# An attention and mixture-of-experts kernel: mixture tiles of 256 rows, the first layer weight-stationary

**Profile.** The page is one execution under the profiler, slowest core; times in us unless marked ns, Lnnn a source line. Parts: engine busy times, 40 slices in busy tenths (PEclk is TensorE's granted clock), DMA queues, the critical chain, the costliest instruction groups (busy, mean ns, idle before and its releaser), DMA issues.

```text
span 770.0 us, 14259 instructions
## 1 busy us (share of the span) xinstructions
PE 584.1 (76%) x3610; PEld 506.0 (66%) x3611; DVE 549.0 (71%) x1237; ACT 284.0 (37%) x553; POOL 361.1 (47%) x372
## 2 busy tenths in 40 slices
PE   6978879889779846766540299999999999999200
PEld 3867778778678735666540188888888888888100
DVE  7569999999999988999658355444444444444395
ACT  2542234335243312213155034344434444443294
POOL 2204555547677776777766612222222222222296
PEclk8988989999897967667765599999999999999755
DMA  8141100011111120111114212222222222221583
GB/s 300 36 94 38 28 29 28 28 28 56 49 55 35 32 77 31 56 56 55 60 47 130 78 50 70 68 68 68 68 68 68 68 68 68 63 67 55 213 327 136
DMA packets 32105, 58.16 MB, mean 76 GB/s; under 512 B 5709, under 2 KB 21224, under 8 KB 31552
## 3 DMA queue, kind: packets, MB, share of 16 engines
q1 hardware_dynamic: 24288, 38.87, 16.1%
q0 software_dynamic: 6480, 17.77, 6.7%
q10 hardware_dynamic: 1296, 1.05, 0.5%
HBM read 32.21 MB, written 23.94 MB: 73 GB/s over the span
## 4 chain that ended last, share of the span: by engine, by line
PE 36%; POOL 19%; issue 19%; DVE 13%; DMA 2%; ACT 1%; DVEq 1%; POOLq 0%; SPq 0%; ACTq 0%
POOL rows_in L791 7%; PE psA L616 4%; PE psA L617 4%; PE psC L616 4%; PE psA L620 4%; PE psC L620 4%; PE psC L617 4%; PE psB L677 4%; POOL wval L662 4%; DVE raw L947 3%; PE psT L677 2%; PE psA L612 2%; POOL w1l L810 2%; DVE wval L662 2%; POOL ln_var L751 2%
## 5 line engine op out<-in xcount | busy, mean ns | idle before, releaser
L551 POOL DMA_INDIRECT rows_back<-ysb,xid x71 | 68.1, 959 | 214.3 <-DVE xid L505 206.4
L1443 PE MATMUL psC<-con,wval 128*128 128x128 f32 x896 | 117.0, 298 | 5.2 <-POOL wval L662 3.6
L1443 PEld LDWEIGHTS psC<-con,wval 128*128 128x128 f32 x896 | 115.5, 214 | 5.4 <-issue 5.3
L486 DVE TENSOR_TENSOR xgl<-psT,xgh 128x256 fp32r<-128x256 f32 x71 | 30.2, 425 | 117.4 <-ACT xgh L434 117.4
L662 POOL TENSOR_TENSOR wval<-fw,V 128x1536 f32<-128x1536 f32 x32 | 95.5, 3004 | 16.7 <-DVE fw L987 13.5
L935 DVE TENSOR_TENSOR prod<-Q,K 128x1792 f32<-128x1792 f32 (+1 forms) x32 | 84.0, 2630 | 0.2
L616 PE MATMUL psC<-w2l,hTh 128*128 x284 | 76.1, 302 | 0.0
L448 ACT ACTIVATE hr<-psA 128x512 f32<-128x512 f32 x71 | 42.5, 599 | 75.6 <-PE psA L620 75.6
L617 PE MATMUL psC<-w2h,hTh 128*128 x284 | 70.0, 280 | 0.0
L616 PE MATMUL psA<-w1l,xgh 128*128 x142 | 69.3, 488 | 0.0
L791 POOL DMA_INDIRECT rows_in<-xr,slots x56 | 56.4, 1006 | 23.7 <-issue 19.2
(11 more groups left out here) (197 smaller groups left out, 1272.5 us busy)
## 6 DMA issues: line engine op xcount, KB each, us to landing
xg<-rows_in SPq DMA_DIRECT2D x71, 129.0 KB, 2.2
yp<-rows_back SPq DMA_DIRECT2D x16, 512.0 KB, 10.0
xs<-in_x SPq DMA_DIRECT2D x4, 1024.0 KB, 11.3
w1r<-in_w SPq DMA_DIRECT2D x8, 512.0 KB, 3.6
w2r<-in_w SPq DMA_DIRECT2D x8, 512.0 KB, 3.9
out_x<-fin SPq DMA_DIRECT2D x8, 512.0 KB, 2.6
rows_in<-fill SPq DMA_DIRECT2D x11, 129.0 KB, 3.4
rows_back<-ysb,xid POOLq DMA_INDIRECT x71, 2.5
```

Source lines behind the costliest of these rows:

```text
L551: nc.gpsimd.indirect_dma_start(rows_back, bass.IndirectOffsetOnAxis(ap=xid[:, k:k + 1], axis=0), ysb[:, k, :], None).then_inc(s_yst[k], 16)
L1443: mm = nc.tensor.matmul(psW[:, (i * C + c) * P:(i * C + c + 1) * P], wval[:, c, w * D + i * P:w * D + (i + 1) * P], ident, start=(w == 0), ...
```

**Starting point.**

| what | value |
|---|---|
| median of three runs | 772.8 us |
| the profiled execution's own time | 771.83 us |
| its span | 770.0 us |
| busy: PE, PEld, DVE | 584.1 (76%), 506.0 (66%), 549.0 (71%) us |
| busy: ACT, POOL | 284.0 (37%), 361.1 (47%) us |
| first transposes of the mixture begin | 438.0 us |
| L551 scatter of a tile's results, POOL, x71 | mean 959 ns |
| L441 high part of the hidden tile, ACT, 128x512, x51 in 440 to 640 us | mean 587 ns |
| L511 low part of the hidden tile, DVE, 128x512, x71 | mean 692 ns |
| L810 low part of the first layer's weights, POOL, 128x1024, x3 in 385 to 446 us | mean 2355 ns |
| `xg<-rows_in` load, 129 KB, x71 | 2.2 us from issue to landing |

**Reference program.**

```python
x = x + layernorm(attention(layernorm(x)))     # windowed attention, 7 wide, 16 heads
z = layernorm(x)
raw_gate = softmax(z @ gate)                   # gate is 256 x 8
mask = one_hot(top_k(raw_gate, 2)).sum(-2)
g = mask * raw_gate
g = g / max(g.sum(-1), 1e-12)
h = relu(z @ W1[e] + b1[e])                    # W1[e] is 256 x 512
y = h @ W2[e] + b2[e]                          # W2[e] is 512 x 256
x = x + layernorm(sum_e g[e] * y[e])
```

**Change tried.** A tile has 256 rows in two blocks, and there are 39 of them. In the first layer the weights are the stationary operand and the transposed rows are streamed, so the hidden tile comes out transposed; its bias is added by ScalarE with the ReLU. The split of the first layer's weights is made anew for each tile, the high part by ScalarE and the low part by GpSimd, into two buffers; the second layer's weights are split ahead of the tiles, where the first layer's were. The buffers of rows, row numbers and results go from four tiles to two.

```diff
-    ROOM = N + P
-    TILES = N * TOPK // P + E - 1
+    BLOCKS = 2
+    TM = BLOCKS * P
+    ROOM = N + TM
+    TILES = N * TOPK // TM + E - 1
...
-        xg = sb(ctx, "xg", [P, 4, RW])
-        xoff = sb(ctx, "xoff", [P, 3])
-        xid = sb(ctx, "xid", [P, 4], I32)
-        xgh = sb(ctx, "xgh", [P, 2, KC, P], F32R)
-        xgl = sb(ctx, "xgl", [P, 2, KC, P], F32R)
-        ysb = sb(ctx, "ysb", [P, 4, D])
-        hr = sb(ctx, "hr", [P, 2, F])
-        hTh = sb(ctx, "hTh", [P, 2, FC, P], F32R)
-        hTl = sb(ctx, "hTl", [P, 2, FC, P], F32R)
+        w1h = sb(ctx, "w1h", [P, 2, EW], F32R)
+        w1l = sb(ctx, "w1l", [P, 2, EW], F32R)
+        xg = sb(ctx, "xg", [P, 2, BLOCKS, RW])
+        xoff = sb(ctx, "xoff", [P, 3, BLOCKS])
+        xid = sb(ctx, "xid", [P, 2, BLOCKS], I32)
+        xgh = sb(ctx, "xgh", [P, 2, KC, TM], F32R)
+        xgl = sb(ctx, "xgl", [P, 2, KC, TM], F32R)
+        ysb = sb(ctx, "ysb", [P, 2, BLOCKS, D])
+        hTh = sb(ctx, "hTh", [P, 2, FC, TM], F32R)
+        hTl = sb(ctx, "hTl", [P, 2, FC, TM], F32R)
+        psH = [[psA[0], psA[1]], [psB[0], psB[1]]]
...
             def load_rows(j, k):
-                need(sp, s_xgp, j - 3)
-                need(sp, s_xid, j - 3)
+                k = k % 2
+                need(sp, s_xgp, j - 1)
+                need(sp, s_xid, j - 1)
                 first = sp.value_load(jobs[0:1, 1, ds(j, 1)], min_val=0,
-                                      max_val=E * ROOM + SPARE - P)
-                sp.dma_start(xg[:, k, :], rows_in[ds(first, P), :]).then_inc(s_xg[k], 16)
+                                      max_val=E * ROOM + SPARE - TM)
+                sp.dma_start(xg[:, k, :, :], blocks(rows_in[ds(first, TM), :])).then_inc(s_xg[k], 16)
...
+            for k in range(2):
+                sp.wait_ge(s_yst[k], 16 * BLOCKS * ((TILES + 1 - k) // 2))
...
         def stage4_act(act):
+            act.wait_ge(s_b1, 16)
+            act.wait_ge(s_jobs, 2)
+
             def rows_high(j, k):
                 act.wait_ge(s_xgp, j + 1)
-                need(act, s_h, j - 1)
+                need(act, s_h, 2 * j - 2)
                 k = k % 2
-                nc.scalar.copy(xgh[:, k, :, :], psT[k][:, 0:D].rearrange("p (c m) -> p c m", c=KC)) \
+                nc.scalar.copy(xgh[:, k, :, :], psT[k][:, :].rearrange("p (c m) -> p c m", c=KC)) \
                   .then_inc(s_xgh, 1)

-            def hidden_high(j, k):
-                act.wait_ge(s_hTp, j + 1)
-                need(act, s_y, j - 1)
+            act.wait_ge(s_wraw[0], 16 * E)
+
+            def tile_weights_high(j, k):
+                e = act.value_load(jobs[0:1, 0, ds(j, 1)], min_val=0, max_val=E - 1)
                 k = k % 2
-                nc.scalar.copy(hTh[:, k, :, :], psB[k][:, :].rearrange("p (c m) -> p c m", c=FC)) \
-                  .then_inc(s_hTh, 1)
-
-            def relu(j, k):
-                act.wait_ge(s_h, j + 1)
-                need(act, s_hTp, j - 1)
+                need(act, s_h, 2 * j - 2)
+                need(act, s_tl, j - 1)
+                nc.scalar.copy(w1h[:, k, :], w1r[:, ds(e * EW, EW)]).then_inc(s_th, 1)
+
+            def hidden_parts(j, k):
+                e = act.value_load(jobs[0:1, 0, ds(j, 1)], min_val=0, max_val=E - 1)
                 k = k % 2
-                nc.scalar.activation(hr[:, k, :], psA[k][:, 0:F], ACT.Relu).then_inc(s_hr, 1)
-
-            run_steps(act, TILES, [(0, rows_high), (2, hidden_high), (1, relu)], 4)
+                for n in range(2):
+                    act.wait_ge(s_h, 2 * j + n + 1)
+                    need(act, s_hTl, 2 * j + n - 1)
+                    for f in (2 * n, 2 * n + 1):
+                        at = (f % 2) * TM
+                        mv = nc.scalar.activation(hr[n][:, f % 2, :], psH[k][n][:, at:at + TM], ACT.Relu,
+                                                  bias=b1T[:, ds(e * FC + f, 1)])
+                    mv.then_inc(s_hr, 1)
+                    act.wait_ge(s_hr, 2 * j + n + 1)
+                    need(act, s_y, j - 1)
+                    nc.scalar.copy(hTh[:, k, 2 * n:2 * n + 2, :], hr[n]) \
+                      .then_inc(s_hTh, 1)
+
+            run_steps(act, TILES, [(0, tile_weights_high), (0, rows_high), (1, hidden_parts)], 4)
...
             def number(j, k):


-                v.wait_ge(s_xg[k], 4 * (j - k) + 16)
+                k = k % 2
+                v.wait_ge(s_xg[k], 8 * (j - k) + 16)
                 need(v, s_xid, j)
-                w = xg[:, k, D + 1:D + 2]
-                nc.vector.tensor_tensor(xoff[:, 0:1], w, mark[:, ds(j, 1)],
+                w = xg[:, k, :, D + 1]
+                each = lambda a: a.to_broadcast([P, BLOCKS])
+                nc.vector.tensor_tensor(xoff[:, 0, :], w, each(mark[:, ds(j, 1)]),
                                         ALU.not_equal).then_inc(s_xoff, 1)
-                nc.vector.scalar_tensor_tensor(xoff[:, 1:2], w, 0.0, past[:, ds(j, 1)], ALU.is_equal,
-                                               ALU.mult).then_inc(s_xoff, 1)
+                nc.vector.scalar_tensor_tensor(xoff[:, 1, :], w, 0.0, past[:, ds(j * BLOCKS, BLOCKS)],
+                                               ALU.is_equal, ALU.mult).then_inc(s_xoff, 1)
                 apart(v, (s_xoff, 3 * j + 2))
-                nc.vector.scalar_tensor_tensor(xoff[:, 2:3], xoff[:, 0:1], float(N), xoff[:, 1:2],
+                nc.vector.scalar_tensor_tensor(xoff[:, 2, :], xoff[:, 0, :], float(N), xoff[:, 1, :],
                                                ALU.mult, ALU.add).then_inc(s_xoff, 1)
                 apart(v, (s_xoff, 3 * j + 3),
-                      (s_yst[k], 4 * (j - k)))
-                nc.vector.tensor_tensor(xid[:, k:k + 1], xoff[:, 2:3], xg[:, k, D:D + 1],
+                      (s_yst[k], 8 * BLOCKS * (j - k)))
+                nc.vector.tensor_tensor(xid[:, k, :], xoff[:, 2, :], xg[:, k, :, D],
                                         ALU.add).then_inc(s_xid, 1)

             def hidden_low(j, k):
-                v.wait_ge(s_hTh, j + 1)
                 k = k % 2
-                nc.vector.tensor_tensor(hTl[:, k, :, :].rearrange("p c m -> p (c m)"), psB[k][:, :],
-                                        hTh[:, k, :, :].bitcast(F32).rearrange("p c m -> p (c m)"),
-                                        ALU.subtract).then_inc(s_hTl, 1)
+                for n in range(2):
+                    v.wait_ge(s_hTh, 2 * j + n + 1)
+                    flat = lambda a: a.rearrange("p c m -> p (c m)")
+                    f = slice(2 * n, 2 * n + 2)
+                    nc.vector.tensor_tensor(flat(hTl[:, k, f, :]), flat(hr[n]),
+                                            flat(hTh[:, k, f, :].bitcast(F32)),
+                                            ALU.subtract).then_inc(s_hTl, 1)

             def copy_out(j, k):
+                k = k % 2
                 v.wait_ge(s_y, j + 1)
-                need(v, s_yst[k], 4 * (j - k))
-                nc.vector.tensor_copy(ysb[:, k, :], psC[k % 2][:, 0:D]).then_inc(s_ys, 1)
-
-            run_steps(v, TILES, [(0, rows_low), (2, hidden_low), (3, copy_out), (1, number), (1, weights)],
+                need(v, s_yst[k], 8 * BLOCKS * (j - k))
+                nc.vector.tensor_copy(ysb[:, k, :, :].rearrange("p b d -> p (b d)"), psC[k][:, :]) \
+                  .then_inc(s_ys, 1)
+
+            run_steps(v, TILES, [(0, rows_low), (1, hidden_low), (3, copy_out), (1, number), (1, weights)],
...
             def scatter_back(j, k):
                 apart(pool, (s_xid, j + 1), (s_ys, j + 1))
-                nc.gpsimd.indirect_dma_start(
-                    rows_back, bass.IndirectOffsetOnAxis(ap=xid[:, k:k + 1], axis=0),
-                    ysb[:, k, :], None).then_inc(s_yst[k], 16)
-
-            run_steps(pool, TILES, [(0, scatter_back)], 4)
+                k = k % 2
+                for b in range(BLOCKS):
+                    nc.gpsimd.indirect_dma_start(
+                        rows_back, bass.IndirectOffsetOnAxis(ap=xid[:, k, b:b + 1], axis=0),
+                        ysb[:, k, b, :], None).then_inc(s_yst[k], 16)
+
+            def tile_weights_low(j, k):
+                e = pool.value_load(jobs[0:1, 0, ds(j, 1)], min_val=0, max_val=E - 1)
+                k = k % 2
+                pool.wait_ge(s_th, j + 1)
+                nc.gpsimd.tensor_tensor(w1l[:, k, :], w1r[:, ds(e * EW, EW)],
+                                        w1h[:, k, :].bitcast(F32), ALU.subtract).then_inc(s_tl, 1)
+
+            pool.wait_ge(s_jobs, 2)
+            run_steps(pool, TILES, [(0, tile_weights_low), (3, scatter_back)], 4)
...
         def stage4_pe(pe):
             pe.wait_ge(s_jobs, 2)
-            pe.wait_ge(s_wlo[0], NU)
-            pe.wait_ge(s_wlo[1], E)
+            pe.wait_ge(s_wlo, NU)
             pe.wait_ge(s_bias, 7)

             def turn_rows(j, k):
-                pe.wait_ge(s_xg[k], 4 * (j - k) + 16)
+                k = k % 2
+                pe.wait_ge(s_xg[k], 8 * (j - k) + 16)
```

(210 more changed lines are left out.)

18 lines of the change are left out of this document (7 added, 11 removed).

**After the run.** New time over old: 1.465, so slower.

The kernel takes 1132.1 us (median of 4 runs, 1131.36 to 1134.65) against 772.86 us; the ratio is 1.465, 95% interval [1.463, 1.467]. The direction of the forecast held; the size lies above its range of 975 to 1120 us.

A forecast was written before the change was run, and what follows sets the result against it. Rings of two were taken to bound the mixture by a closed chain: 14.3 us plus 0.8 for the clock, 15.1 a tile; 37 turns and 12 us give 571 against 276, near 1068; taken as 1060 us, range 975 to 1120.

The forecast's parts named there:

- TensorE alone would be faster: Mixture stage: as TensorE work alone, 39 tiles at about 6.3 us make 244 us against 276, some 27 us saved.
- the prediction's rival: Mixture stage: buffers come free in time, TensorE stays the limit at 6.3 us a tile, about 746 us; faster got 5%.
- The closed chain: Mixture stage, rings of two: load waits for row number, that for a scatter, that for VectorE's copy; one turn per tile.
- The sum of the chain: One turn per mixture tile: terms sum to 14.3 us, with 0.8 us for TensorE's clock 15.1 us.
- The ends of the stage: Mixture stage, outside the thirty-seven turns: about 12 us at the ends.
- GpSimd's start: Between output copy and first scatter in the chain: no term of its own; all hand-overs together got 0.4 us.
- hand-overs: Passing from engine to engine in one turn of the mixture's chain: 0.4 us in all.
- TensorE's clock: Mixture tile: TensorE under half busy, so its clock is 0.75 as in earlier gaps, adding about 0.8 us a tile.
- The row number: VectorE's operation in the chain, after the scatter's landing and before the next load: 0.3 us.
- this work hides in the waits: Mixture stage: ScalarE's and GpSimd's work on each tile's weights hides in the waits; no time added.
- The start of the stage hardly moves: Start of the mixture stage: GpSimd's scatter still ends last, VectorE's shorter work ahead is off the path; hardly any shift.

**Why the direction was right and the size too small.**

**The main cause.** The change shrinks three rings (loaded rows, row numbers, results) from four tiles to two, and this closes a chain that each tile goes round once: load, transposes and first layer, ReLU and split, output copy, scatter, its landing, row number, next load. The changed kernel takes 1132.1 us; with four buffers in each of the three rings and nothing else changed back it takes 760.8 us, faster than the 773.4 us of the kernel before (ratio 0.984, [0.982, 0.986]). With two buffers in each ring the old kernel takes 1149.2 us (one run). So the rings cost 371 us in the new shape and 376 us in the old one, and the rest of the change gains about 12 us.

**TensorE alone would be faster: right.** The prediction put the new tile at 6.3 us of TensorE's work. With rings of four and GpSimd's subtraction, which makes the low part of the first layer's weights for each tile, cut to 64 of 1024 columns (the rest left out), a tile took 6.40 us and the kernel 740.0 us; the prediction's rival, with TensorE the limit, said 746 us. With the whole subtraction it was 7.03 us a tile and 760.8 us: that rival left out that GpSimd's subtraction holds up VectorE's.

**The closed chain: right, and two of its links opened one at a time.** The prediction had the load wait for a row number, the row number for a scatter, and the scatter for a copy behind the next low part. With four buffers for the row numbers only, the scatter left the chain: 983.1 us (one run). With four for the rows only, the load and the first layer left it: 799.8 us (one run), 7.93 us a tile, where VectorE's row number still waited for the scatter that the copy just ahead of it had released. The ring of results was not widened alone. The first layer stands in the chain by TensorE's own order alone: it is that of the tile loaded one turn before and began (714.47 us) before ScalarE started to split the rows just transposed (714.85 us), but it comes behind the transposes that wait for the load. Whether the other order opens the chain was not tried.

**The sum of the chain: too small, 15.1 us foretold and 17.0 us measured a tile.** That is the step that failed; over 37 turns it is some 72 us. The prediction's own sum gave 1068 us, from which it took 1060 without a reason given. The ends of the stage took some 7 us more than the 12 it allowed; against that, the tiles before took 283.7 us and not 276, and the stage began 5.8 us earlier. One turn, from transposes at 713.70 us to the next at 730.71 us:

| term | foretold us | measured us |
|---|---|---|
| transposes and first layer | 3.4 + 0.8 for the clock | 5.0 |
| ReLUs and high part | 1.35 | 1.7 |
| low part and output copy | 1.4 | 1.3 |
| GpSimd's start of the scatter | none | 0.8 |
| two scatters, to the landing | 3.8 | 3.7 |
| from the landing to the end of the row number | 0.3 | 1.0 |
| SyncE to the issue | 1.1 | 0.9 |
| load | 2.5 | 2.7 |
| hand-overs | 0.4 | in the terms |

Three terms make the difference. *TensorE's clock:* the prediction took the mean of a stretch, 0.75, and spread it over 3.4 us; by that clock they become 4.5 us, 1.1 more and not 0.8, and even this is short of 5.0. What lies in the chain is TensorE's work right behind the 9 us gap, and there the clock was at its lower level (1.2 GHz): the transposes, 1.1 us in place of 0.6, and the first 12 of 24 matmuls, 0.21 us apart in place of 0.12. Over 33 tiles it was 8 to 12 matmuls. The second layer, which is not in the chain, has the higher one (2.4 GHz). *GpSimd's start:* from the copy's end to the first scatter 0.78 us passed; the prediction had only its 0.4 us for all hand-overs together. *The row number:* it takes 0.84 us in place of 0.16 and ends as GpSimd's 2.35 us subtraction of a later tile's weights ends (710.09 and 710.07 us); with that subtraction nearly gone it took 0.16 us. The prediction said that this work hides in the waits: TensorE does not wait for it, but it stretches an operation of the chain. The other terms, the 0.4 us of hand-overs with them, came out 0.3 us shorter together.

**The terms are not additive.** Without most of GpSimd's subtraction, but with rings of two, the row number took 0.16 us again and the kernel still 1130.0 us, 17.04 us a tile. TensorE stayed at the lower level for 19 matmuls in place of 12. So the subtraction cost the changed kernel at most the 2 us between the two medians, and the ranges of their runs overlap; the 0.7 us of the table is a piece of the turn, not a price. Why the rise of the clock moved by just that much stays open.

The Trainium skill's page "TensorE: Matmul & The Clock Gate", section "HAM oscillation — how this bites in real kernels", describes bursts of matmuls that each begin at half clock behind a wait for a DMA, and the trace agrees: 260.7 us of waits for the load in 29 tiles, and behind each the transposes and 8 to 12 matmuls at the lower level.

**The start of the stage hardly moves: right.** It came 5.8 us earlier (431.4 against 437.2 us). GpSimd's last scatter of rows began 6.1 us earlier (425.30 against 431.44 us), and VectorE spent less on the weights just before (from 380 to 438 us 2.4 us in place of 9.2); whether the one follows from the other is not shown. The end of the kernel did not move (49.1 us).

**What to carry to other kernels.**

When a change makes a tile larger and a ring shorter, write down for each ring what must end before a buffer is free, and follow it through the engines' own order of stages: if the way comes back to the same tile number plus the ring's length, the loop's time is that way's length divided by the tiles it spans, and no engine's busy time tells it. Here two buffers did not do where the way back held the landing of a scatter (1132.1 us against 760.8 with four). And price TensorE's work in such a chain by the level of the clock behind the gap, not by the mean of the stage: behind gaps of 9 us it began at the lower level in all 33 tiles. Behind a gap of 4.3 us, with four buffers for the row numbers only, one burst began at 0.12 us from start to start and went to 0.21 within 1 us.

**What the runs showed of the hardware.**

- VectorE's subtraction with both inputs in SBUF stands nearly still while GpSimd's subtraction runs, also when VectorE's began first. With rings of four, one began at 537.77 us, GpSimd's at 537.94 us for 2.38 us, and VectorE's took 3.10 us in place of 0.69, its own time and GpSimd's added up. An operation on two columns that began 0.6 us into such a subtraction took 1.78 us in place of 0.15. GpSimd's own mean went only from 2348 to 2393 ns. Of VectorE's operations on 512 columns with an input in PSUM four lay wholly beside GpSimd's subtraction, and they took 684 to 692 ns as elsewhere. The Trainium skill, page "GPSIMD Engine Reference", section "Key points", says that GpSimd shares its SBUF interfaces with VectorE, with contention for instructions of two SBUF inputs; the trace agrees, with 2157 and 1649 ns against 692.
- A load of 258 KB landed 2.6 us after its issue and one of 129 KB 2.2 us: twice the bytes cost 0.4 us.
- An indirect scatter landed 2.4 us after its issue began, a second one of the same engine began 1.28 us after the first, and GpSimd began the first 0.7 to 0.8 us after the copy that it waited for.
